# Layer 2 of a two-layer transformer: other TensorE work placed by slot, the load of the heads issued by SP, the output projection a turn later

**Profiler page.** How to read it: one execution, slowest core, us unless ns; L and a number is a source line. 1 busy time by engine, 2 the same in 40 slices (tenths; PEclk the granted TensorE clock), 3 DMA queues, 4 the chain that set the end, 5 groups by cost and what they waited for, 6 DMA issues and landing times.

```text
span 1357.9 us, 25481 instructions
## 1 busy us (share of the span) xinstructions
PE 1150.2 (85%) x10270; PEld 658.3 (48%) x10286; DVE 807.4 (59%) x1589; ACT 596.7 (44%) x802; POOL 506.9 (37%) x476
## 2 busy tenths in 40 slices
PE   3999999999995467989888889898898898898773
PEld 1676767667674224435435345344344344354321
DVE  2778686776853266666565675665675675665600
ACT  0544343443430012555454455455555454554562
POOL 1344353433432552353352461461561551541000
PEclk9999999999997767899998999999999899999987
DMA  5000000000000321432433433433433423424111
GB/s 184 8 17 8 9 16 9 17 8 9 1 1 13 77 60 44 86 98 72 104 111 74 104 90 87 112 88 85 116 87 88 108 79 90 114 78 97 43 59 56
DMA packets 83181, 88.53 MB, mean 65 GB/s; under 512 B 11495, under 2 KB 65784, under 8 KB 82936
## 3 DMA queue, kind: packets, MB, share of 16 engines
q1 hardware_dynamic: 63912, 56.86, 18.3%
q10 hardware_dynamic: 19152, 30.04, 6.7%
HBM read 43.28 MB, written 34.41 MB: 57 GB/s over the span
## 4 chain that ended last, share of the span: by engine, by line
PE 39%; DVE 10%; DMA 9%; ACT 5%; issue 2%; ACTq 2%; POOL 1%; SPq 0%; POOLq 0%; DVEq 0%
PE l_AVB L1068 8%; PE l_MB L1014 6%; DMA head_rows<-l_avs 6%; PE l_G L1122 5%; PE l_X L1140 4%; PE l_TB L1051 4%; ACT l_E L948 3%; DVE l_negmax L1192 3%; PE l_MB L1032 3%; DVE l_negmax L1194 3%; PE l_TB L1032 2%; DVE l_negmax L1197 2%; DMA recip_rows<-l_recip 1%; PE l_G L1100 1%; PE l_G L1127 1%
## 5 line engine op out<-in xcount | busy, mean ns | idle before, releaser
L948 ACT ACTIVATE l_E<-l_TB 128x1024 f32<-128x1024 f32 x320 | 328.0, 1025 | 345.1 <-PE l_TB L1032 248.4
L1192 DVE TENSOR_REDUCE l_negmax<-l_MB 128x2 f32<-128x1024 f32 x128 | 156.6, 1223 | 71.2 <-PE l_MB L1032 69.3
L1068 PE MATMUL l_AVB<-l_E,l_V 128*16 128x512 f32 (+3 forms) x2048 | 197.0, 459 | 1.3 <-ACT l_E L948 1.3
L1014 PE MATMUL l_MB<-l_K,l_Q 48*128 48x512 bf16 (+3 forms) x1024 | 130.5, 314 | 76.1 <-DVE l_negmax L1192 27.3
L1194 DVE TENSOR_REDUCE l_negmax<-l_MB 128x2 f32<-128x768 f32 x128 | 122.6, 958 | 108.6 <-PE l_MB L1032 107.2
L1051 PE MATMUL l_TB<-l_Q,l_K 51*128 51x512 bf16 (+3 forms) x1024 | 126.9, 306 | 52.0 <-ACT l_E L948 49.8
L1014 PEld LDWEIGHTS l_MB<-l_K,l_Q 48*128 48x128 bf16 x1024 | 34.7, 95 | 246.0 <-DVE l_negmax L1192 99.2
L903 POOL TENSOR_TENSOR l_normed<-l_heads,l_normed 128x512 f32<-128x512 f32 x16 | 20.3, 1268 | 341.4 <-DMA l_normed<-recip_rows 341.4
L1197 DVE TENSOR_REDUCE l_negmax<-l_MB 128x4 f32<-128x1024 f32 x64 | 78.4, 1224 | 103.0 <-PE l_MB L1032 103.0
L853 POOL TENSOR_TENSOR l_rope<-l_rope,consts_sb 128x1024 f32<-128x1024 f32 x32 | 75.3, 2352 | 150.3 <-DMA l_rope<-l_rope 150.3
L262 POOL TENSOR_TENSOR l_rh<-l_rw,l_rr 128x512 f32<-128x512 f32 x64 | 83.0, 1298 | 55.0 <-DVE l_rw L562 55.0
(11 more groups left out here) (161 smaller groups left out, 2306.0 us busy)
## 6 DMA issues: line engine op xcount, KB each, us to landing
head_rows<-l_avs ACTq DMA_DIRECT2D x64, 256.0 KB, 2.7
qk_parts<-l_parts SPq DMA_DIRECT2D x32, 384.0 KB, 3.7
l_Q<-qk_parts SPq DMA_DIRECT2D x192, 64.0 KB
l_K<-qk_parts SPq DMA_DIRECT2D x192, 64.0 KB
l_rope<-l_rope SPq DMA_DIRECT2D x64, 128.0 KB, 2.0
resid<-x SPq DMA_DIRECT2D x16, 256.0 KB, 2.8
l_heads<-head_rows ACTq DMA_DIRECT2D x16, 256.0 KB, 3.8
l_normed<-recip_rows ACTq DMA_DIRECT2D x16, 256.0 KB, 3.3
```

The costliest lines, as they stand in the source:

```text
L948: nc.scalar.activation(E[:, j % 2, 1024 * n:1024 * n + 1024], TB[:, :, :].rearrange("p b c -> p (b c)"), ACT.Exp, scale=SCALE).then_inc(ex ...
L1014: pe.matmul(MB[:, h % 2, lo:lo + w], Q[rows, m.par, g, qt * P:w], K[rows, m.par, g, 0:w], start=i < 2, stop=False, skip_group_check=True)
L1068: mm = pe.matmul(AVB[32 * h:32 * h + VW, kb * P:S], V[:, t.par, kb, 4 * q + h, :], E[:, buf, c:c + w], start=(kb == 0), stop=(kb == NT - 1))
L1192: last = red(negmax[:, m.par, 3, h:h + 2], MB[:, :, :], AX.X, ALU.max, negate=True)
```

**Old kernel.**

| | before |
|---|---|
| median of 3 runs | 1361.92 us |
| the profiled execution | 1359.69 us |
| its span in the profile | 1357.9 us |
| TensorE (PE) busy | 1150.2 us, 85% |
| VectorE (DVE) busy | 807.4 us, 59% |
| ScalarE (ACT) busy | 596.7 us, 44% |
| GpSimd (POOL) busy | 506.9 us, 37% |
| from 600 to 1250 us, TensorE waits for the exponentials (L948) | 38.3 us, 29 times, longest 3.2 |
| there, TensorE waits for the reductions (L1192, L1195, L1197) | 13.8 + 8.9 + 7.1 us |
| there, ScalarE stands without a releaser in the profile ("issue") | 58.2 us, 13 times, longest 5.0 |
| one wi matmul into G in the slot that starts at 849.37 us | 1.12 us |
| granted TensorE clock, 800 to 850 us | 0.97 |

**Task.**

```python
xn = _layernorm(x)
q, k, v = (xn @ W.T for W in (Wq, Wk, Wv))        # (B, T, 16, 8)
q, k = _apply_rotary(q, cos, sin), _apply_rotary(k, cos, sin)
scores = einsum('bhqd,bhkd->bhqk', q, k) * Dh ** -0.5
attn = softmax(where(causal, -inf, scores))
a = einsum('bhqk,bhkd->bhqd', attn, v) @ Wo.T
top1 = argmax(softmax(xn @ gate_W.T + gate_b))
f = sum over experts i of (top1 == i) * (relu(xn @ wi.T + wi_b + (xn @ lora_A[i].T) @ lora_B[i].T) @ wo.T + wo_b)
x = x + a + f
```

**Change tried.**

`BEGUN_AT`, `HIDDEN_AT` and `FFN_AT` say in which slot TensorE does which piece of the feed-forward part; `general` and the other engines follow them. Slots 5, 10 and 15 have no other work any more, slot 0 keeps the transposes of xn (into G[1] now). SP issues the load of the heads, between its store of the parts of q and its loads of the stack of Q. The reload of the reciprocals, the multiplication on GpSimd, the output projection and the last addition of a sequence come a turn later, so the engines run one turn more.

```diff
         SPLIT_AT = {4: (0, 0), 5: (0, 1), 6: (0, 2), 7: (0, 3), 8: (1, 0), 9: (1, 1), 10: (1, 2), 11: (1, 3)}
-        BEGUN_AT, HIDDEN_AT = {5: 0, 6: 1, 13: 2, 14: 3}, {12: (0, 1), 14: (2, 3)}
+
+        BEGUN_AT, HIDDEN_AT = {4: 0, 6: 1, 11: 2, 12: 3}, {8: (0, 1), 13: (2, 3)}
+        FFN = [(i, c) for i in range(NT) for c in range(NC)]
+        FFN_AT = {14: FFN[0:3], 16: FFN[3:5], 17: FFN[5:9], 18: FFN[9:12], 19: FFN[12:16]}
...
             def turn(sp, s, on):
-                a, t, v = s.back(1), s.back(3), s.back(5)
-                if on[5]:
-                    sp.wait_ge(x2_ok, v.i + 1)
-                    sp.dma_start(out_d[bass.ds(v.i, 1), :, :].rearrange("s (t p) d -> p (s t) d", p=P),
-                                 resid[:, bass.ds(v.i * S, S)].rearrange("p (t d) -> p t d", d=D)).then_inc(stored, 16)
-                if on[1]:
-                    swap_pairs(sp, a, 0)
+                a, t, u, v = s.back(1), s.back(3), s.back(4), s.back(5)
                 if on[3]:
                     sp.wait_ge(mT_ok, t.i + 1)
                     for half in range(2):
                         lo = 64 * half + ROWS
                         sp.dma_start(Q[lo:lo + 3, t.par, :, :], mT[half:3 * NH:2, :]).then_inc(m_in, 16)
                 if on[1]:
+                    swap_pairs(sp, a, 0)
                     swap_pairs(sp, a, 1)
-                if on[1]:
                     store_parts(sp, a, 0)
+                if on[4]:
+                    load_heads(sp, u)
+                if on[1]:
                     load_stack(sp, a, 0)
                     store_parts(sp, a, 1)
                     load_stack(sp, a, 1)
+                if on[5]:
+                    sp.wait_ge(x2_ok, v.i + 1)
+                    sp.dma_start(out_d[bass.ds(v.i, 1), :, :].rearrange("s (t p) d -> p (s t) d", p=P),
+                                 resid[:, bass.ds(v.i * S, S)].rearrange("p (t d) -> p t d", d=D)).then_inc(stored, 16)
+
+            def load_heads(sp, u):
+                for r in range(2):
+                    sp.wait_ge(o_out[r], 16 * 2 * (u.i + 1))
+
+                if past(u.i):
+                    sp.wait_ge(rec_ok, u.i)
+                    sp.wait_ge(normed_ok, u.i)
+                o = o_d[u.par].rearrange("(h r) n -> h r n", r=32)
+                sp.dma_start(denom[:, :], o[:, DH, :].rearrange("h (b n) -> h b n", b=8)).then_inc(o_in, 16)
+                sp.dma_start(heads[:, :], o[:, 0:DH, :]).then_inc(o_in, 16)
 
...
                 for k in range(4 * UN):
+                    if k == 3 and on[5]:
+                        pool.wait_ge(o_in, 32 * (v.i + 1))
+                        pool.wait_ge(r_in, 16 * (v.i + 1))
+                        nc.gpsimd.tensor_tensor(normed[:, :], heads[:, :], normed[:, :], ALU.mult).then_inc(normed_ok, 1)
                     if k in SPLIT_AT and on[1]:
...
-            def load_heads(u):
-                for r in range(2):
-                    act.wait_ge(o_out[r], 16 * 2 * (u.i + 1))
-
-                if past(u.i):
-                    act.wait_ge(rec_ok, u.i)
...
-                    if k == 12 and on[4]:
-                        load_heads(u)
...
-                    if k in (0, 5, 10) and on[4]:
-                        store_heads(u, 1 + k // 5)
-                    if k == 15 and on[3]:
-                        store_heads(t, 0)
-                    if k == 15 and on[4]:
+                    if k in STORED_AT:
+                        seq, q, live = value_quad_of(STORED_AT.index(k), t, u, on)
+                        if live:
+                            store_heads(seq, q)
+                    if k == 16 and on[4]:
                         store_recip(u)
-                    if k == 16 and on[4]:
-                        load_recip(u)
+                    if k == 0 and on[4]:
+                        store_heads(u, 1)
+                    if k == 0 and on[5]:
+                        load_recip(v)
                     if k == 0 and on[1]:
                         act.wait_ge(xT_ps, a.i + 1)
 
                         if past(NC * a.i):
                             act.wait_ge(hid_ps, NC * a.i)
-                        nc.scalar.activation(xnT[:, :], X[:, :], ACT.Copy).then_inc(xT_ok, 1)
...
-                    if k == 10 and on[1]:
+                    if k == 7 and on[1]:
                         act.wait_ge(low_ps, a.i + 1)
                         nc.scalar.activation(lowT[:, :], X[:, :], ACT.Copy).then_inc(lowT_ok, 1)
...
-                    if n == 4:
-                        seq, q, live = value_quad_of(j, t, u, on)
+                    if k in COPIED_AT:
+                        seq, q, live = value_quad_of(COPIED_AT.index(k), t, u, on)
                         if live:
                             act.wait_ge(av_ps, 4 * seq.i + q + 1)
 
...
 
-                    if past(a.i):
-                        pe.wait_ge(ffn_ok, a.i)
+                    if past(NC * a.i):
+                        pe.wait_ge(hid_ok, NC * a.i)
                     for i in range(NT):
-                        mm = pe.transpose(X[:, i * P:(i + 1) * P], xn[:, i, :], identf)
+                        mm = pe.transpose(G[1][:, i * P:(i + 1) * P], xn[:, i, :], identf)
                     mm.then_inc(xT_ps, 1)
-                if k == 2 and on[3]:
+                if k == 1 and on[3]:
                     pe.wait_ge(max_chain.sem, max_chain.steps * (t.i + 1))
-                    if on[1]:
-                        pe.wait_ge(xT_ok, a.i + 1)
-                    pe.wait_ge(ffn_ok, 1)
+                    pe.wait_ge(ffn_ok, min(t.i + 2, NSEQ))
                     for i in range(NT):
...
+                if k == 1 and on[1]:
+                    pe.wait_ge(xT_ok, a.i + 1)
+                    if past(v.i):
+                        pe.wait_ge(x2_ok, v.i)
+                    pe.matmul(G[0][:, :], prm("wq"), xnT[:, :], start=True, stop=True).then_inc(q_ps, 1)
...
-
-                    if past(NC * a.i):
-                        pe.wait_ge(hid_ok, NC * a.i)
-
-                    if past(a.i - 3):
-                        pe.wait_ge(x2_ok, a.i - 3)
-                    pe.matmul(G[0][:, :], prm("wq"), xnT[:, :], start=True, stop=True).then_inc(q_ps, 1)
+                    pe.matmul(G[1][:, :], prm("wk"), xnT[:, :], start=True, stop=True).then_inc(k_ps, 1)
                 if k == 3 and on[1]:
-                    pe.matmul(G[1][:, :], prm("wk"), xnT[:, :], start=True, stop=True).then_inc(k_ps, 1)
-                if k == 4 and on[1]:
+                    if past(a.i):
...
-                if k == 10 and on[1]:
+                if k == 7 and on[1]:
                     pe.wait_ge(top_chain.sem, top_chain.steps * (a.i + 1))
                     for i in range(NT):
                         mm = pe.transpose(X[:, i * P:(i + 1) * P], low[:, i, :], identf)
                     mm.then_inc(low_ps, 1)
+                if k == 9 and on[1]:
+                    pe.wait_ge(lowT_ok, a.i + 1)
+                    for i in range(NT):
+                        mm = pe.matmul(X[:, i * P:(i + 1) * P], xnT[:, i * P:(i + 1) * P], prm("wv"),
+                                       start=True, stop=True)
+                    mm.then_inc(v_ps, 1)
                 if k in BEGUN_AT and on[1]:
                     c = BEGUN_AT[k]
                     if c < 2:
                         pe.wait_ge(raw_ok, 2 * a.i + c + 1)
                     else:
-                        if past(NC * a.i + c - 1):
-                            pe.wait_ge(hid_ok, NC * a.i + c - 1)
+                        pe.wait_ge(hid_ok, NC * a.i + c - 1)
                     pe.matmul(G[c % 2][:, :], prm("wi")[:, c * P:(c + 1) * P], xnT[:, :], start=True, stop=False)
                 for c in HIDDEN_AT.get(k, ()) if on[1] else ():
                     if c == 0:
...
-                if k == 15 and on[1]:
-                    pe.wait_ge(lowT_ok, a.i + 1)
-                    for i in range(NT):
-                        mm = pe.matmul(X[:, i * P:(i + 1) * P], xnT[:, i * P:(i + 1) * P], prm("wv"),
-                                       start=True, stop=True)
-                    mm.then_inc(v_ps, 1)
-                for i in {17: (0, 1), 18: (2, 3)}.get(k, ()) if on[1] else ():
-                    if i == 0:
-                        pe.wait_ge(hid_ok, NC * (a.i + 1))
-                        pe.wait_ge(v_ok, a.i + 1)
-                    for c in range(NC):
-                        mm = pe.matmul(X[:, i * P:(i + 1) * P], hid[:, c, i * P:(i + 1) * P],
-                                       prm("wof")[:, c * D:(c + 1) * D], start=(c == 0), stop=(c == NC - 1))
-                    if i == NT - 1:
-                        mm.then_inc(ffn_ps, 1)
-                if k == 19 and on[4]:
-                    pe.wait_ge(normed_ok, u.i + 1)
-                    if on[1]:
-                        pe.wait_ge(hid_ok, NC * (a.i + 1))
+                if k == 16 and on[5]:
+                    pe.wait_ge(normed_ok, v.i + 1)
```

(136 more changed lines are left out.)

**After the run.** New time over old: 1.0169, so slower.

The changed kernel takes 1387.38 us (1385.2 to 1391.24, four runs) against 1364.26 us of the kernel before in the same comparison: ratio 1.0169, 95% interval 1.0102 to 1.0236. It is slower, by 1.7%. The forecast was 1328 us, with 1303 to 1354 us as its range.

The account below looks back on a forecast made before the run. The prediction took TensorE to set the pace in layer 2's steady turns. Its terms, 3.5 - 0.5 - 0.6 = 2.4 us a turn over 14 turns, gave 34 us: 1328 us, range 1303 to 1354.

Parts of the forecast that it names:

- The wait for the exponentials: TensorE, layer 2: 38.3 of 650 us, mainly from ScalarE standing in slot 12; its end, with the slow work behind, gains 3.5 us a turn.
- the slow stretch: TensorE's work after its slot 13 pause: a wi matmul takes 2.05 us, elsewhere 1.12; estimated at 1.5 us a turn.
- The other placing: Moving the other matmuls: emptied slots 5, 10, 15 wait about 0.8 us more each, slots 7 to 9 get work; 0.5 us a turn lost.
- SP's queue: Q's loads stand behind the load of the heads, so K lands at about 832 us; 0.6 us a turn taken off.
- The start of the next turn: The next turn, starting at 836 us in the kernel before, would start near 831 us.
- The way to the other side: K lands 4 us late each turn, TensorE stalls at slot 0: 1 us a turn lost, 1376 us; slower by over 1%: 0.09.
- its rival: The slower case: K 4 us late each turn, TensorE stalling at slot 0, 1376 us; slower by over 1%: 0.09.
- the stack term: The 0.6 us a turn taken off because the loads of Q and K on SP come behind the load of the heads.

**Why the prediction was wrong.**

The main cause of the slower kernel is the place of the load of the heads in SP's order. It stands ahead of the loads of Q, and SP waits there 8.7 us a turn until the heads stored in slot 10 have landed. Everything behind is late, Q, the store of K's parts and K, and TensorE stands 4.1 us on average at the start of each turn. With that load put behind the store of K's parts and nothing else altered, the kernel took 1319.91 us in place of 1387.38, ratio to the kernel before 0.9596 in place of 1.0169; the 49.1 us of waiting at the turn's start vanished, and the turn went from 55.0 to 48.9 us.

**The wait for the exponentials would go: right, and priced too low.** The prediction gave the stand of ScalarE on the heads and the slow stretch behind it 3.5 us a turn. TensorE's 38.3 us for the exponentials, 3.1 us a turn, are gone from the profile after. With the load moved behind the store of K's parts, TensorE's busy time also fell, from 46.3 us a turn before to 43.8, at a granted clock of 0.99 in place of 0.96: some 5.4 us in all. Two parts of the change are needed for that: with the heads on SP but the reciprocals still reloaded in the same turn, ScalarE stood 71.6 us at that reload instead of 36.1, and TensorE still lost 34.9 us; with the reciprocals a turn later but the heads loaded by ScalarE, it lost 38.4.

**The other placing was called near neutral, 0.5 us a turn lost: right in its sign, its size not settled.** Between 600 and 1250 us the waits for the reductions rose from 2.4 us a turn (29.8 us in 12.5 turns) to 4.3 (50.6 in 11.8), and to 4.9 with that load moved. The reduction of 1.22 us sets the length of a first slot, and where TensorE has no other work there it waits 1.02 to 1.09 us. A wait of 1.0 us in slot 7 was not foreseen: VectorE does three steps of the choice of expert in slot 5 now, and its reduction of slot 6 comes late. With three pieces put back into slots 5, 10 and 15 the kernel with that load moved ran 23 us faster, 1.6 us a turn. But with the load of the heads given back to ScalarE, and all else as changed, the kernel took 0.5% more than the kernel before, which is 0.5 us a turn, the size forecast; that kernel also reloads the reciprocals a turn later, so no run gives the price of the placing by itself.

**SP's queue was to take back 0.6 us a turn: this step failed.** It measured 6.1, the 55.0 us of a turn less the 48.9 with the load moved; by the ratios 1.0169 and 0.9596 it is 78 us, 5.6 a turn over 14. The order of events was foreseen, and its sum was too short: 18.6 us from the load of the heads until K has landed. In one turn of the changed kernel it was 24.5, from 810.35 to 834.89: the issue of the heads 1.36, of Q 4.26, until K's parts could be read 7.97, the issue of K 5.37, its landing 5.58; over 12 turns it was 22.0 to 28.2, on average 25.1. Of the 6 us that are missing some 2.3 lie in the wait for K's parts (forecast 5.7), 1.3 in the issue of K (4.1) and 2.4 in the landing (3.2). The 5.7 us were read from one turn of the kernel before, from the store of K's parts at 811.21 to the loads at 816.91; over 13 turns there it was 4.8 to 6.5 us, and 4.9 to 9.7 in 12 turns of the changed kernel. Why it grew stays open.

The start of the next turn was set too early as well, at 831 us: that is 5 us ahead of the 836 of the kernel before, while the gains of a turn summed to 3.0. Its own figures had K 1 us late (832 against 831), of which it took off 0.6. The way to the other side that the prediction named, K 4 us late and TensorE standing at the start of the turn, is what happened; it gave 0.09 to slower by over 1%.

**The clock behind the new wait was not counted.** The prediction counted the slow stretch as a gain where a pause went, and in its rival put in 4 us of waiting and nothing for the clock: 1376 us. The wait came as described, 4.1 us, and TensorE's busy time rose as well, from 43.8 us a turn with the load moved to 46.6, while its other waits were 0.7 shorter: together about the 6.1 us. The work behind the wait runs slow: the transposes of xn take 1.11 us instead of 0.66 in the ten turns of twelve that start behind a wait of 2.40 to 7.01 us, and 0.66 behind the other two, of 1.36 and 1.93 us. The granted clock over 600 to 1250 us is 0.95 after, and 0.99 with the load moved. The Trainium skill, "TensorE: Matmul & The Clock Gate", section "HAM oscillation — how this bites in real kernels", describes a loop that waits for a DMA in each pass and begins each burst of work at the low clock; ten of the twelve starts of a turn agree.

Without the stack term the prediction's sum was 3.0 us a turn, 42 us, about 1320 us. That the kernel with SP's order altered took 1319.91 us is chance: in that comparison the kernel before took 1375.73 us, so the gain was 56 us, 4.0 a turn over 14. In the traces the turn fell by 2.9 us (51.8 to 48.9), but by other terms than the forecast ones: the wait and the clock gave some 5.4 us instead of 3.5, and the waits for the reductions took 2.5 instead of 0.5. Two terms that were too small largely cancelled. (These traces come from two comparisons, in which the kernel before differed by 11 us, 0.8 a turn, and the differences a turn are uncertain by about as much.) A wait moved off one engine was priced as if the engine that takes it had nothing to lose, but for 0.6 us.

**What to carry to other kernels.**

When a DMA with a wait moves to another engine's queue, look at what stands behind it there: a queue issues in order, and the wait, 8.7 us a turn here, delays every transfer behind it, related or not. Put it behind the last transfer that doesn't depend on it, best into a wait that the queue has anyway. When a chain of transfers is added up for a new order, read each stretch (end of issue to data readable, with what lies in the queue) from many turns and not from one, and hold the longest sums against the moment at which the consumer starts; where the slack is a few us, the landing decides.

**What the runs showed of the hardware that was not expected.**

Counted from the end of Q's issue, the parts of K could be read 6.4 to 8.1 us later in the kernel before (on average 7.3, over 13 turns) and 4.9 to 9.7 in the changed one (7.9, over 12), though their store went out 1.6 us and 0.04 us after that end. The transfers of Q that are still under way may set this more than the store does; no run moved the store alone, and with the load of the heads given back to ScalarE it was 7.1 to 9.8 us (8.6), so this is not shown. The last load of K, issued at 829.31 us, let the maxima start at 834.89, 5.6 us later; over 12 turns it was 4.0 to 9.2.

The transfers were the same ones on the same queue in the run of 1387 us and in that of 1320; only their order differed. The Trainium skill, "DMA: Bandwidth & Descriptors", section "Issuing engines are not separate DMA queues", says that transfers issued by different engines share the same DMA engines, and that issuing from several saves the sequencer's time alone. The sequencer's time is what moved here: ScalarE's stand of 58.2 us in 13 times went, and SP's sequencer stood 104.8 us in 12 in its place. The sharing of the DMA engines is tested by no run here.
